# The feed-forward of layer 0 in three fp32r terms, its operands split on the chip, in place of fp32 products

## The chip, the cores and the metric

The kernel runs on one core of one Trainium2 chip. The metric is the device time of one execution in microseconds; the median of three runs is given before the change. The core has five engines with instruction queues of their own: TensorE (PE, matrix products), VectorE (DVE), ScalarE (ACT), GpSimd (POOL) and SyncE (SP, here only a queue for DMAs). They order themselves by semaphores. In the code a wait is `engine.wait_ge(semaphore, count)` and a signal is `.then_inc(semaphore, n)`.

## The reference

Two decoder layers on x of 2 x 512 tokens by 512 features, each sub-layer followed by a residual addition and a layer norm. In order: causal attention, an 8-bit quantised cross-attention, the feed-forward that is changed here, a gated linear recurrence, a second cross-attention, and a mixture of experts. The one that matters:

```python
def _L0_ffn_ref(x, A, B, W, bias):            # A 64 x 16 x 512, B 64 x 512 x 16, W 512 x 512
    TOPK = 4
    vecs = jnp.einsum('arh,bsh->bsar', A, x)              # 64 "arrows" of 16 numbers per token
    arrows = jnp.linalg.norm(vecs, axis=-1)
    _, idx = jax.lax.top_k(arrows, TOPK)
    routes = jax.nn.one_hot(idx, arrows.shape[-1], dtype=x.dtype).sum(-2) / TOPK
    v = jnp.einsum('bsa,bsar->bsr', routes, vecs)
    delta = jnp.einsum('bsa,ajr,bsr->bsj', routes, B, v)
    base = jnp.einsum('bsh,jh->bsj', x, W) + bias
    return base + delta
...
x = _layernorm(x + _L0_ffn_ref(x, L0_ffn_A, L0_ffn_B, L0_ffn_W, L0_ffn_bias), axis=-1)
```

The choice of the four longest arrows is why precision matters in the first product.

## The kernel before, in words

Tokens are worked on in 8 tiles of 128 (TT = 8). x lies twice in the on-chip memory: `x_tok` with tokens on the partitions and `x_feat` with features on the partitions, in FT = 4 blocks of 128. All weights, all activations and the matrix memory (eight banks of 128 x 512 fp32, `bank(i)`) have fixed places by hand; the places of one sub-layer's weights are taken over by those of a later one, so that loads wait until the last reader is done. Each engine's program is written out in order; there is no planner.

Between two sub-layers: TensorE multiplies by the output weights, VectorE adds the result to `x_tok` tile by tile and takes its statistics (`add_tile`, lines 942 to 949), ScalarE takes two square roots (`act_std`), VectorE normalises the 8 tiles (`norm_half`, line 933), TensorE turns each tile (`pe_turn_x`, line 108, four 128 x 128 transposes into bank 6 or 7) and ScalarE copies it into `x_feat` (`act_copy_x`, line 115). GpSimd meanwhile adds the next sub-layer's bias to `x_tok` (`add_bias`, line 1599).

The feed-forward itself, for tile t. TensorE: `linear` of x by A into banks 0 and 1, 2 x 4 products of 128 x 512 ("vecs(t)" below). ScalarE copies the two banks to `ff_vec` (lines 1464, 1465). VectorE squares, sums per arrow, takes the top eight and keeps four, makes `ff_route`, multiplies, sums to v and writes `ff_rv`, routes times v (lines 1128 to 1140, "the chain of VectorE"). TensorE turns `ff_rv` with 8 transposes into banks 2 and 3 (`ff_turn`, line 709, "turn(t)"). ScalarE copies them to `ff_rvt` (lines 1456, 1457). TensorE: `ff_y`, 8 products by B and 4 by W into one bank ("y(t)"). VectorE: `add_tile(2, t)`. TensorE's program in iteration t is vecs(t), turn(t-1), y(t-2). In VectorE's program add_tile(t-2) stands behind the chain of t.

An fp32 product of 128 x 128 by 128 x 512 is one instruction in the code and two rows in the trace. The mixture of experts at the end of this kernel already uses three fp32r terms (high x high, high x low, low x high), with each term one row; `me_xh`, `me_w1h` and `me_w1l` are its operands.

SyncE's queue: the load of `ff_w` waits for the output projection of the cross-attention (`y_made[1]`), then come seven small loads for the recurrence, four weights of the second cross-attention (`ca_wk`, `ca_wv`, `ca_wq`, `ca_wg`), and after `y_made[2]` (the last y of the feed-forward) `ca_wo` and the context `ca_ctx`. `ff_a` and `ff_b` are loaded much earlier.

Of the kernel before, what the change touches and what calls it, by code (L numbers as in the profile page):

```python
# [47 lines left out]
def decoder_program(nc, dram, out):  # L48
    with ExitStack() as ctx:
# [39 lines left out]
        x_normed = [sem(f"x_normed{i}") for i in range(SUB)]  # L89
        x_turned = [sem(f"x_turned{i}") if i not in (3, 6) else None for i in range(SUB)]  # L90
        xf_made = [sem(f"xf_made{i}") if i not in (3, 6) else None for i in range(SUB)]
# [9 lines left out]
        def pe_turn_x(pe, i, src=x_tok):  # L101

            for t in range(TT):
                pe.wait_ge(x_normed[i], t + 1)
                if t >= 2:
                    pe.wait_ge(xf_made[i], t - 1)
# [145 lines left out]
        ff_bias = at("ff_bias", BC + 10, [P, D])  # L252
        ff_load = sem("ff_load")
# [3 lines left out]
        ff_rvt = at("ff_rvt", R + 20, [P, 2, TT, P])  # L257
# [123 lines left out]
        def _(sp):  # L381
# [71 lines left out]
            sp.wait_ge(y_made[1], TT)  # L453
# [51 lines left out]
            for t in range(TT):  # L505
                sp.wait_ge(x_normed[6], t + 1)
# [5 lines left out]
        def _(pe):  # L512
# [82 lines left out]
            for t in range(TT):  # L595
                pe.wait_ge(xf_made[0], t + 1)
# [100 lines left out]
            pe.wait_ge(ff_load, 48)  # L697

            def ff_y(t):
                pe.wait_ge(ff_rvt_made, t + 1)  # L700
                linear(y_bank(2, t), [ff_rvt[:, t % 2, k, :] for k in range(TT)] + cols(x_feat, t * P, (t + 1) * P),
                       cols(ff_b, 0, D) + cols(ff_w, 0, D)).then_inc(y_made[2], 1)
# [25 lines left out]
            pe.wait_ge(xf_made[2], TT)  # L728
# [77 lines left out]
            pe.wait_ge(xf_made[4], TT)  # L806
# [47 lines left out]
            pe.wait_ge(xf_made[5], TT)  # L854
# [63 lines left out]
        def _(dve):  # L918
# [9 lines left out]
            def norm_half(i, half, src, dst, rel=None):  # L928
# [238 lines left out]
            for half in range(2):  # L1167
# [185 lines left out]
        def _(act):  # L1353
# [90 lines left out]
            for hc in range(QC - 2, QC):  # L1444
                if hc == QC - 1:
                    act.wait_ge(qa_of_made, hc)
                qa_take_out(hc)
            act_std(act, 1)
            act_copy_x(act, 1)


            def ff_copy_rv(t):
# [3 lines left out]
                s.copy(ff_rvt[:, t % 2, 0:4, :].rearrange("p a b -> p (a b)"), bank(2)).then_inc(act_step, 1)  # L1456
                s.copy(ff_rvt[:, t % 2, 4:8, :].rearrange("p a b -> p (a b)"), bank(3)).then_inc(ff_rvt_made, 1)
# [128 lines left out]
        def _(pool):  # L1586
# [16 lines left out]
            add_bias(1, qa_pb, x_turned[0], lambda t: t + 1)  # L1603
# [128 lines left out]
```

## Time and profile before

| quantity | value |
|---|---|
| runs | 2068.18, 2061.62, 2067.82 us; median 2067.82 |
| the profiled execution | 2074.42 us, span 2072.5 us |
| granted TensorE clock, mean | 0.929 of full |
| busy: PE, DVE, ACT, POOL | 84%, 59%, 45%, 20% of the span |
| chain that ended last | PE 55%, DVE 17%, issue 8%, ACT 6%, POOL 5%, DMA 5% |

The profiled execution took 6.6 us (0.3%) more than the median. The shares are averages over six sub-layers with different limits. Line numbers in the rows are those of the kernel before. A busy TensorE is not TensorE at its peak: products are pipelined, a row's duration includes the time in the pipeline, and the distance between two starts is what a product costs in a row of products. The clock has two levels in the rows, 1.00 (2.4 GHz) and 0.50 (1.2 GHz).

### The profile page before, as it was taken

How to read it: one execution, taken by the hardware profiler on the slowest of the kernel's cores; microseconds unless marked ns; L12 is line 12 of the kernel's file. 1: busy time of each engine (PE TensorE's matmuls, PEld its weight loads, DVE VectorE, ACT ScalarE, POOL GpSimd, SP SyncE). 2: the span in 40 equal slices, each digit the busy share in tenths (PEclk: the TensorE clock that was granted, in tenths of full speed). 3: DMA queues.
4: the chain of work that ended last, by engine and by line, in shares of the span. 5: the costliest groups of instructions: out<-in, count | busy, mean ns of one | idle time of the engine just before them, and what ended most of it. 6: DMA issues, size and time to landing. Idle time of an engine off the chain costs nothing.

```text
span 2072.5 us, 20885 instructions
## 1 busy us (share of the span) xinstructions
PE 1730.8 (84%) x6864; PEld 885.8 (43%) x6864; DVE 1216.7 (59%) x2631; ACT 923.2 (45%) x1783; POOL 409.7 (20%) x298
## 2 busy tenths in 40 slices
PE   7999989994676677677899877887879888689997
PEld 3466644431333333333444333333334333255885
DVE  1377755594778788776555373455652455433555
ACT  0177720104767677676111231544532555614552
POOL 1000010005767677764200010000000000003000
PEclk9999999995989899889999987989989999979999
DMA  7133320005544444442300101112110111120001
GB/s 290 30 71 74 72 81 0 0 0 142 103 81 107 97 102 87 102 102 57 113 0 0 66 6 46 35 46 75 44 26 0 46 46 40 51 119 1 1 1 41
DMA packets 209338, 124.49 MB, mean 60 GB/s; under 512 B 192848, under 2 KB 192976, under 8 KB 206416
## 3 DMA queue, kind: packets, MB, share of 16 engines
q1 hardware_dynamic: 208944, 118.97, 22.5%
q10 hardware_dynamic: 288, 4.19, 0.6%
q8 instruction: 55, 0.90, 0.2%
q14 instruction: 51, 0.42, 0.1%
HBM read 43.43 MB, written 2.10 MB: 22 GB/s over the span
## 4 chain that ended last, share of the span: by engine, by line
PE 55%; DVE 17%; issue 8%; ACT 6%; POOL 5%; DMA 5%; SPq 3%; POOLq 0%; DVEq 0%; ACTq 0%
PE psum L518 33%; PE psum L803 5%; PE psum L575 4%; POOL qa_rt L1640 3%; PE psum L792 3%; DMA qa_words<-qa_r 2%; ACT qa_r L1412 2%; PE psum L774 2%; PE psum L555 2%; DVE qa_mx L1071 2%; PE psum L564 2%; PE psum L627 1%; DVE ca_rz L1257 1%; PE psum L674 1%; DVE x_tok L933 1%
## 5 line engine op out<-in xcount | busy, mean ns | idle before, releaser
L1412 ACT ACTIVATE qa_r<-psum,qa_nb,qa_sq 128x1024 uint8<-128x1024 f32 (+1 forms) x299 | 320.4, 1076 | 127.4 <-DVE qa_nb L1078 127.0
L627 PE MATMUL psum<-qa_ka,qa_qa 96*128 96x512 bf16 x512 | 171.5, 423 | 130.9 <-ACT qa_r L1412 112.8
L1640 POOL CAST qa_rt<-qa_words 128x2048 bf16<-128x2048 uint8 x128 | 242.3, 1893 | 145.8 <-DMA qa_words<-qa_r 119.1
L1220 DVE TENSOR_REDUCE ca_mx<-psum 128x1 f32<-128x512 f32 x256 | 169.0, 687 | 163.3 <-PE psum L774 161.4
L1065 DVE TENSOR_REDUCE qa_mx<-psum 128x1 f32<-128x1024 f32 x128 | 156.2, 1220 | 19.3 <-PE psum L627 19.0
L774 PE MATMUL psum<-ca_ks,ca_qs 97*128 97x512 f32 x256 | 114.6, 452 | 49.1 <-DMA ca_qs<-ca_qp 32.5
L664 PE MATMUL psum<-qa_rt,qa_v 128*32 128x256 bf16 x1024 | 146.2, 291 | 0.0
L1676 POOL TENSOR_TENSOR me_wgl<-me_wg,me_wgh 128x2048 fp32r<-128x2048 f32 x2 | 9.0, 4503 | 668.3 <-ACT me_wgh L1572 668.3
L792 PE MATMUL psum<-ca_qs,ca_ks 99*128 99x512 f32 x256 | 123.7, 485 | 19.8 <-ACT ca_e_hi L1549 16.7
L627 PEld LDWEIGHTS psum<-qa_ka,qa_qa 96*128 96x128 bf16 x512 | 31.3, 99 | 222.8 <-ACT qa_r L1412 167.5
L1549 ACT ACTIVATE ca_e_lo<-psum 128x512 f32<-128x512 f32 x128 | 73.1, 595 | 117.5 <-PE psum L792 115.5
L664 PEld LDWEIGHTS psum<-qa_rt,qa_v 128*32 128x32 bf16 x1024 | 94.3, 102 | 71.8 <-issue 53.8
L1071 DVE TENSOR_REDUCE qa_mx<-psum 128x1 f32<-128x512 f32 x128 | 87.7, 685 | 57.2 <-PE psum L627 54.2
L1374 ACT ACTIVATE sa_p<-sa_s,sa_nm 128x128 f32<-128x128 f32 (+3 forms) x128 | 72.0, 562 | 67.6 <-DVE sa_nm L1005 66.0
L1059 DVE TENSOR_REDUCE qa_mx<-psum 128x1 f32<-128x512 f32 x128 | 87.1, 681 | 20.9 <-PE psum L627 20.9
L575 PE MATMUL psum<-sa_pt,sa_v 128*32 128x128 f32 x640 | 95.4, 281 | 1.3 <-ACT sa_pt L1382 1.3
L792 PEld LDWEIGHTS psum<-ca_qs,ca_ks 99*128 99x128 f32 x256 | 50.3, 197 | 100.2 <-issue 66.9
L774 PEld LDWEIGHTS psum<-ca_ks,ca_qs 97*128 97x128 f32 x256 | 51.8, 203 | 78.1 <-DMA ca_qs<-ca_qp 34.8
L1344 DVE TENSOR_TENSOR me_u<-psum,me_rq 128x512 f32<-128x512 f32 x64 | 44.3, 692 | 68.2 <-ACT me_rq L1578 68.2
L1549 ACT ACTIVATE ca_e_hi<-psum 128x512 f32<-128x512 f32 x128 | 76.1, 597 | 16.1 <-PE psum L792 14.1
L1005 DVE CUSTOM_DVE_ANT_0 sa_s<-psum,decay 128x128 f32<-128x128 f32 (+3 forms) x128 | 62.7, 490 | 32.3 <-PE psum L555 32.2
L803 PE MATMUL psum<-ca_e_hi,ca_v 128*64 128x512 f32 x256 | 77.7, 721 | 0.4 <-ACT ca_e_hi L1549 0.4
(248 smaller groups left out, 3201.2 us busy)
## 6 DMA issues: line engine op xcount, KB each, us to landing
ca_ks<-ca_kp SPq DMA_DIRECT2D x96, 128.0 KB, 2.3
ca_qs<-ca_qp SPq DMA_DIRECT2D x96, 64.0 KB, 2.0
sa_qs<-sa_high SPq DMA_DIRECT2D x32, 128.0 KB, 2.3
sa_ks<-sa_high SPq DMA_DIRECT2D x32, 128.0 KB, 2.3
qa_ctx<-in_ctx SPq DMA_DIRECT2D x1, 4096.0 KB, 13.6
ca_ctx<-in_ctx SPq DMA_DIRECT2D x2, 2048.0 KB, 10.3
me_w<-in_me_w SPq DMA_DIRECT2D x2, 2048.0 KB, 9.1
x_feat<-in_x_feat SPq DMA_DIRECT2D x2, 1024.0 KB, 8.0
```

The lines of the kernel that those rows point to most:

```text
L518: ins = mm(o, a, b, start=(i == 0), stop=(i == len(lhs) - 1))
L575: ins = mm(bank(6 + b)[h % 4 * HD:h % 4 * HD + HD, t * P:(t + 1) * P], sa_v[:, b * TB + j, h * HD:(h + 1) * HD], sa_pt[:, n % 3, j * P:(j ...
L627: return mm(bank(b), qa_qa[0:3 * HD, h % 2, t, :], qa_ka[0:3 * HD, h % 2, k * 4:k * 4 + 4, :].rearrange("p a b -> p (a b)"), start=True, s ...
L664: ins = mm(bank(7)[o, j * 2 * P:(j + 1) * 2 * P], qa_v[:, k, h * HD:(h + 1) * HD], qa_rt[:, p % 3, k, :], start=(k == 0), stop=(k == KT - 1))
L774: mm(bank(n % 2), ca_qs[0:KA, j, t * P:(t + 1) * P], ca_ks[0:KA, j, c * 512:(c + 1) * 512], start=True, stop=True).then_inc(ca_s, 1)
L792: mm(bank(2 + n % 2), ca_ks[0:KE, j, k * P:(k + 1) * P], ca_qs[0:KE, j, :], start=True, stop=True).then_inc(ca_st, 1)
L803: mm(bank(4 + u % 2)[rows, :], ca_v[:, k, h // 2, h % 2 * HD:h % 2 * HD + 2 * HD], ca_e(n), start=(k < 2), stop=(k >= KB - 2)).then_inc(ca ...
L1065: v.tensor_reduce(qa_mx_at(n, 1), psum[:, b:b + 2, :].rearrange("p a b -> p (a b)"), AX_X, ALU.max).then_inc(qa_max, 1)
L1220: v.tensor_reduce(ca_mx[:, i // 2, i % 2:i % 2 + 1], bank(n % 2), AX_X, ALU.max).then_inc(ca_max, 1)
L1412: return s.activation(qa_r[:, n % 3, key:key + keys], scores, ACT.Exp, bias=qa_nb[:, h % 2, t:t + 1], scale=qa_sq[:, t, h:h + 1], accum_ou ...
L1549: s.activation(ca_e(n), bank(2 + n % 2), ACT.Exp).then_inc(ca_exp, 1)
L1640: g.tensor_copy(qa_rt[:, p % 3, :, n % 2 * P:(n % 2 + 1) * P].rearrange("p (b j) q -> p b j q", j=2), qa_words[:, n % 3, :, :].bitcast(U8) ...
```

## The change

The three products of the feed-forward (x by A, routes times v by B, x by W) take each operand as a high part, rounded to fp32r, and a rest, and add three fp32r terms: high x high, high x rest, rest x high. The parts are made on the chip:

- Weights: ScalarE casts A, W and B to their high parts, GpSimd subtracts these for the rests. TensorE waits for all three (`ff_low`) ahead of the first product.
- x: ScalarE's copy of the turned tile becomes the cast to `ff_xh`; VectorE then subtracts it from the same bank into `ff_xl`. TensorE's turn of tile t waits for VectorE's subtraction of tile t-2, which stands in VectorE's program behind all 8 norms.
- Routes times v: ScalarE's two copies become casts to `ff_rvh`, VectorE subtracts twice per tile (`ff_split_rv`). In VectorE's program the split of tile t-1 stands ahead of the chain of tile t.
- Places: the high parts lie where the second cross-attention's weights were loaded during the feed-forward, so all of those loads now stand behind `y_made[2]`. The load of `ff_w` no longer waits for `y_made[1]`, only for the last product of the quantised attention (`qa_pv`).
- The per-sub-layer semaphores `x_normed`, `x_turned` and `xf_made` become one each, with offsets.

```diff
+        ff_ah = at("ff_ah", WA + 8, [P, FT, ARROWS * RANK], F32R)
+        ff_bh = at("ff_bh", WA + 24, [P, TT, D], F32R)
+        ff_wh = at("ff_wh", BC, [P, FT, D], F32R)
+        ff_al = at("ff_al", WB + 8, [P, FT, ARROWS * RANK], F32R)
...
@@ SyncE
-            sp.wait_ge(y_made[1], TT)
             sp.wait_ge(qa_pv, QT)
             load(ff_w[:, :, :], "ff_w", ff_load)
...
+            sp.wait_ge(y_made[2], TT)
+            load(ca_wv[:, :, :], "ca_wv", ca_load)
             load(ca_wk[:, :, :], "ca_wk", ca_load)
-            load(ca_wv[:, :, :], "ca_wv", ca_load)
             load(ca_wq[:, :, :], "ca_wq", ca_load)
             load(ca_wg[:, :, :], "ca_wg", ca_load)
-            sp.wait_ge(y_made[2], TT)
             load(ca_wo[:, :, :], "ca_wo", ca_load)
@@ TensorE
-            pe.wait_ge(ff_load, 48)
+            pe.wait_ge(ff_low, 3)
+
+            def linear3(o, lhs_high, lhs_low, rhs_high, rhs_low):
+                last = len(lhs_high) - 1
+                for i, (ah, al, bh, bl) in enumerate(zip(lhs_high, lhs_low, rhs_high, rhs_low)):
+                    mm(o, ah, bh, start=(i == 0), stop=False)
+                    mm(o, ah, bl, start=False, stop=False)
+                    ins = mm(o, al, bh, start=False, stop=(i == last))
+                return ins
@@ VectorE
+            for t in range(TT):
+                dve.wait_ge(ff_xh_made, t + 1)
+                o = slice(t * P, (t + 1) * P)
+                v.tensor_tensor(ff_xl[:, :, o], bank(XT0 + t % 2).rearrange("p (f t) -> p f t", f=FT),
+                                ff_xh[:, :, o].bitcast(F32), ALU.subtract).then_inc(xf_made, 1)
+
+            def ff_split_rv(t):
+                dve.wait_ge(ff_rvh_made, 2 * t + 2)
+                if t >= 2:
+                    dve.wait_ge(y_made[2], t - 1)
+                for half in range(2):
+                    o = slice(half * 4, half * 4 + 4)
+                    ins = v.tensor_tensor(ff_rvl[:, t % 2, o, :]..., bank(2 + half), ff_rvh[:, t % 2, o, :]..., ALU.subtract)
+                ins.then_inc(ff_rvt_made, 1)
...
             for t in range(TT):
+                if t >= 1:
+                    ff_split_rv(t - 1)
                 dve.wait_ge(ff_vec_out, t + 1)
@@ ScalarE
+            act.wait_ge(ff_load, 48)
+            for high, x in ((ff_ah, ff_a), (ff_wh, ff_w), (ff_bh, ff_b)):
+                if x is ff_b:
+                    act.wait_ge(qa_of_made, QC)
+                s.copy(high[:, :, :], x[:, :, :]).then_inc(ff_high, 1)
             act_std(act, 1)
-            act_copy_x(act, 1)
+            for t in range(TT):
+                act.wait_ge(x_turned, turned_at[1] + t + 1)
+                s.copy(ff_xh[:, :, t * P:(t + 1) * P], bank(XT0 + t % 2)...).then_inc(ff_xh_made, 1)
@@ GpSimd
+            for i, (x, high, low) in enumerate(((ff_a, ff_ah, ff_al), (ff_w, ff_wh, ff_wl), (ff_b, ff_bh, ff_bl))):
+                pool.wait_ge(ff_high, i + 1)
+                g.tensor_tensor(low[:, :, :], x[:, :, :], high[:, :, :].bitcast(F32), ALU.subtract
+                                ).then_inc(ff_low, 1)
```

How the instructions stand. First TensorE around turn(1) and the beginning of y(0), before:

```order
L518 MATMUL psum<-ff_a,x_feat 128x512 x8
L709 MATMUL psum<-ident,ff_rv 128x128 x8
L518 MATMUL psum<-ff_b,ff_rvt 128x512 x8
L518 MATMUL psum<-ff_w,x_feat 128x512 x4
L518 MATMUL psum<-ff_a,x_feat 128x512 x8
```

The same place now (h and l at a name's end are high part and rest):

```order
L731 MATMUL psum<-ident,ff_rv 128x128 x8
L712 MATMUL psum<-ff_bh,ff_rvh 128x512
L713 MATMUL psum<-ff_bl,ff_rvh 128x512
L714 MATMUL psum<-ff_bh,ff_rvl 128x512
L712 MATMUL psum<-ff_bh,ff_rvh 128x512
```

The order of the steps is the same; every product has become three instructions.

VectorE from the last norms of the sub-layer before to the chain of tile 1, before:

```order
L933 TENSOR_SCALAR x_tok<-x_tok,meanvar,rstd 128x512 x4
L1124 MEMSET ff_norm 128x4
L1128 TENSOR_TENSOR ff_sq<-ff_vec 128x1024
...
L1140 TENSOR_TENSOR ff_rv<-ff_route,ff_v 128x1024
L1128 TENSOR_TENSOR ff_sq<-ff_vec 128x1024
```

And now:

```order
L958 TENSOR_SCALAR x_tok<-x_tok,meanvar,rstd 128x512 x4
L1152 TENSOR_TENSOR ff_xl<-psum,ff_xh 128x4x128 x8
L1167 MEMSET ff_norm 128x4
L1173 TENSOR_TENSOR ff_sq<-ff_vec 128x1024
...
L1185 TENSOR_TENSOR ff_rv<-ff_route,ff_v 128x1024
L1162 TENSOR_TENSOR ff_rvl<-psum,ff_rvh 128x512 x2
L1173 TENSOR_TENSOR ff_sq<-ff_vec 128x1024
```

Eight subtractions came in behind the norms, and two behind each chain and ahead of the next one.

## Rows read from the trace of the kernel before

**Rows 1.** The page: the chain that ended last, by engine.
```profile
PE 55%; DVE 17%; issue 8%; ACT 6%; POOL 5%; DMA 5%; SPq 3%; POOLq 0%; DVEq 0%; ACTq 0%
```
**Rows 2.** The same chain in time order: start us, us, what.
```profile
1041.38 1.09 PE psum L709 x8
1042.47 17.17 PE psum L518 x40
...
1143.86 20.62 PE psum L518 x48
```
**Rows 3.** Windows: stretch, length, busy us of PE, PEld, DVE, ACT, POOL, clock, DMA share, GB/s.
```profile
1041.00:1164.00 123.00, 122.67 (x329) 57.39 (x328) 56.59 (x82) 13.69 (x27) 0.00 (x0) 1.00 0.00 0
```
**Rows 4.** Groups by line and form, PE: xcount, busy us, mean ns, idle before.
```profile
L518 PE MATMUL psum<-ff_a,x_feat 128*128 128x512 f32 x128 | 56.3, 593 | 1.3 <-ACT ff_vec L1465 1.3
L518 PE MATMUL psum<-ff_b,ff_rvt 128*128 128x512 f32 x128 | 56.3, 592 | 0.0
...
L518 PE MATMUL psum<-ff_w,x_feat 128*128 128x512 f32 x64 | 28.8, 592 | 0.0
```
**Rows 5.** Timeline of PE: start us, us, operation, idle before and its releaser.
```profile
1904.66 0.39 PE L518 MATMUL psum<-me_xh,me_w1l 128*128 128x512 f32 x1
...
1906.93 0.39 PE L518 MATMUL psum<-me_xl,me_wgh 128*128 128x512 f32 x1
```
**Rows 6.** Timeline of PE at the feed-forward's entry, and after the recurrence.
```profile
1009.39 5.02 PE L108 MATMUL psum<-ident,x_tok 128*128 128x128 f32 x24 [2.44 <-DVE x_tok L933]
...
1016.93 7.03 PE L518 MATMUL psum<-ff_a,x_feat 128*128 128x512 f32 x16
1025.22 7.10 PE L518 MATMUL psum<-ff_a,x_feat 128*128 128x512 f32 x16 [1.25 <-ACT ff_vec L1465]
...
1197.84 20.76 PE L518 MATMUL psum<-ca_wv,ca_ctx 128*128 128x512 f32 x48
```
**Rows 7.** Timeline of DVE: norms, one chain, one addition from a bank.
```profile
1008.79 1.92 DVE L933 TENSOR_SCALAR x_tok<-x_tok,meanvar,rstd 128x512 f32<-128x512 f32 x4
...
1010.83 5.55 DVE L933 TENSOR_SCALAR x_tok<-x_tok,meanvar,rstd 128x512 f32<-128x512 f32 x4
...
1025.18 1.23 DVE L1128 TENSOR_TENSOR ff_sq<-ff_vec 128x1024 f32<-128x1024 f32 x1 [8.78 <-ACT ff_vec L1465]
...
1031.81 1.23 DVE L1140 TENSOR_TENSOR ff_rv<-ff_route,ff_v 128x1024 f32<-128x1024 f32 x1
...
1052.88 0.69 DVE L947 TENSOR_TENSOR x_tok<-psum,x_tok 128x512 f32<-128x512 f32 x1 [2.83 <-PE psum L518]
```
**Rows 8.** Timeline of ACT: the last copy of the attention, the four copies of a tile.
```profile
977.73 0.58 ACT L1432 COPY qa_os<-psum 32x512 f32<-32x512 f32 x1 [6.21 <-issue]
...
1059.68 0.59 ACT L1464 COPY ff_vec<-psum 128x512 f32<-128x512 f32 x1 [16.10 <-PE psum L518]
...
1061.11 0.62 ACT L1457 COPY ff_rvt<-psum 128x512 f32<-128x512 f32 x1
```
**Rows 9.** Lines 1572, 1676 and 1599: duration in ns, least, median, most.
```profile
L1572 ACT CAST me_w1h<-me_w x2: 1882/1882/1882, 1878.8 to 1885.7; 128x2048 fp32r<-128x2048 f32 x2
...
L1676 POOL TENSOR_TENSOR me_w1l<-me_w,me_w1h x2: 4503/4503/4503, 1880.8 to 1887.7; 128x2048 fp32r<-128x2048 f32 x2
...
L1599 POOL TENSOR_TENSOR x_tok<-x_tok,ff_bias x8: 1268/1360/1460, 1010.6 to 1019.9; 128x512 f32<-128x512 f32 x8
```
**Rows 10.** Timeline of POOL: its first work after 975.9.
```profile
1010.60 10.59 POOL L1599 TENSOR_TENSOR x_tok<-x_tok,ff_bias 128x512 f32<-128x512 f32 x8 [34.68 <-PE psum L108]
```
**Rows 11.** DMA issues: KB, median us from issue to landing.
```profile
ca_ctx<-in_ctx SPq DMA_DIRECT2D x1, 2048.0 KB, 9.5
ff_w<-in_ff_w SPq DMA_DIRECT2D x1, 1024.0 KB, 4.9
```
**Rows 12.** Windows of one microsecond: the clock is the third value from the end.
```profile
1010.00:1011.00 1.00, 1.00 (x7) 0.96 (x5) 0.96 (x4) 0.45 (x1) 0.41 (x1) 0.50 1.01 426
1013.00:1014.00 1.00, 0.86 (x7) 0.66 (x7) 1.00 (x2) 0.79 (x2) 1.00 (x2) 1.00 1.19 321
1246.00:1247.00 1.00, 1.00 (x2) 0.33 (x1) 0.00 (x0) 0.00 (x0) 0.00 (x0) 0.50 0.00 0
1249.00:1250.00 1.00, 1.00 (x4) 0.33 (x2) 0.00 (x0) 0.00 (x0) 0.00 (x0) 1.00 0.00 0
```

More of the change, by code:

```diff
@@ L88, in decoder_program @@
         var_made, std_made = sem("var_made"), sem("std_made")
-        x_normed = [sem(f"x_normed{i}") for i in range(SUB)]
-        x_turned = [sem(f"x_turned{i}") if i not in (3, 6) else None for i in range(SUB)]
-        xf_made = [sem(f"xf_made{i}") if i not in (3, 6) else None for i in range(SUB)]
+        x_normed, x_turned, xf_made = sem("x_normed"), sem("x_turned"), sem("xf_made")
+        normed_at = [TT * i for i in range(SUB)]
+        turned_at = [0, TT, 2 * TT, None, 3 * TT, 4 * TT]
         bias_in = [sem(f"bias_in{i}") if i not in (3, 4, 5, 6) else None for i in range(SUB)]
@@ L694, in _ @@
             pe_turn_x(pe, 1)
-            pe.wait_ge(ff_load, 48)
+            pe.wait_ge(ff_low, 3)
[6 more added lines that the diff above has]
+                return ins
             def ff_y(t):
                 pe.wait_ge(ff_rvt_made, t + 1)
-                linear(y_bank(2, t), [ff_rvt[:, t % 2, k, :] for k in range(TT)] + cols(x_feat, t * P, (t + 1) * P),
-                       cols(ff_b, 0, D) + cols(ff_w, 0, D)).then_inc(y_made[2], 1)
+                a, b = t * P, (t + 1) * P
+                linear3(y_bank(2, t),
+                        [ff_rvh[:, t % 2, k, :] for k in range(TT)] + cols(ff_xh, a, b),
+                        [ff_rvl[:, t % 2, k, :] for k in range(TT)] + cols(ff_xl, a, b),
+                        cols(ff_bh, 0, D) + cols(ff_wh, 0, D), cols(ff_bl, 0, D) + cols(ff_wl, 0, D)
+                        ).then_inc(y_made[2], 1)
             def ff_turn(t):
@@ L1121, in _ @@
             add_and_norm(1)
+            for t in range(TT):
[7 more added lines that the diff above has]
+                    dve.wait_ge(y_made[2], t - 1)
+                for half in range(2):
+                    o = slice(half * 4, half * 4 + 4)
+                    ins = v.tensor_tensor(ff_rvl[:, t % 2, o, :].rearrange("p a b -> p (a b)"), bank(2 + half),
+                                          ff_rvh[:, t % 2, o, :].rearrange("p a b -> p (a b)").bitcast(F32),
+                                          ALU.subtract)
+                ins.then_inc(ff_rvt_made, 1)
             step(v.memset(ff_norm[:, ARROWS:], -1.0))
             for t in range(TT):
+                if t >= 1:
+                    ff_split_rv(t - 1)
                 dve.wait_ge(ff_vec_out, t + 1)
@@ L1144, in _ @@
                     add_tile(2, t - 2)
+            ff_split_rv(TT - 1)
             add_tile(2, TT - 2)
@@ L1455, in ff_copy_rv @@
                     act.wait_ge(y_made[2], t - 1)
[L1456 to L1457 removed]
+                s.copy(ff_rvh[:, t % 2, 0:4, :].rearrange("p a b -> p (a b)"), bank(2)).then_inc(ff_rvh_made, 1)
+                s.copy(ff_rvh[:, t % 2, 4:8, :].rearrange("p a b -> p (a b)"), bank(3)).then_inc(ff_rvh_made, 1)
             for t in range(TT + 1):
```

52 lines of the change are left out of this document (31 added, 21 removed).

## The prediction

> **What bounds the kernel now.** I read the page's chain first: TensorE carries 55% of it [rows 1], so a change to its products can count. Then the same chain in the feed-forward's stretch. From turn(1) at 1041.38 it is TensorE alone: eight transposes, 40 rows of products, and so on, to two y's of 48 rows that begin at 1143.86 and end at 1164.48 [rows 2]. The window says the same: 122.67 of 123 us busy at full clock, VectorE at 56.59 [rows 3]. Ahead of that, from the first product at 1016.93 [rows 6], the stage waits for a latency: vecs(0), ScalarE's copies, VectorE's chain, twice. So the stage has two regimes: a start of 24.45 us (1016.93 to 1041.38) set by latencies, and 123.1 us set by the products. Together 147.55.
>
> **What a product costs.** Before: 128 + 128 + 64 rows [rows 4] are 320, two per product, so 160 products. 40 rows take 17.17 us [rows 2], 0.429 a row, 0.858 a product. After: three rows of fp32r. The distance in the mixture of experts: from 1904.66 to 1906.93 there are ten starts, 0.227 each, with new weights each time, as here [rows 5]. Three make 0.682, so a product saves 0.176 and 160 save 28.2 us if nothing else holds TensorE. Bounds for a row: 0.227, and above it 0.429, the fp32 row of the same shape, which I keep only as a rival's.
>
> A tile of 20 products costs 13.65 instead of 17.17; with the turn (0.88: from 1041.38 to 1042.47 less overlap, as 18.05 from turn to turn is 17.17 + 0.88) 14.53 instead of 18.05.
>
> **Is VectorE still in time?** Its chain lasts from 1025.18 to 1033.04, 7.86 us [rows 7]. Two subtractions from a bank are new. The nearest row is the addition from a bank, also one bank and one on-chip input of 512: 0.69 [rows 7]; bounds 0.6 and 1.39, the latter a VectorE operation that meets GpSimd [rows 7]. Count from the end of vecs(t): ScalarE's four copies begin 0.2 later and take 2.05 (1059.68 to 61.11 + 0.62 [rows 8]); then two subtractions, 1.45; then the chain: vecs(t)'s end + 11.7. TensorE comes to turn(t) 0.88 + 36 x 0.227 (y, 8.19) + 24 x 0.227 (vecs, 5.46) = 14.5 after the same moment. So TensorE stays the bound with 2.8 to spare; even 1.39 per subtraction leaves 1.4. Before, the chain did not stand behind turn(t-1) at all.
>
> **The start.** It gets longer although its products get shorter, because the split of tile 0 is now ahead of tile 1's chain. With S the first product: vecs(0) 5.5; ScalarE's copies and signals 1.2; chain(0) 7.9; so turn(0) at S + 14.6; turn 0.9; ScalarE's casts 1.2 to 1.3; two subtractions 1.5; chain(1) 7.9: turn(1) at S + 26.2. TensorE does vecs(2) meanwhile and idles 5.2. Before it was 24.45: 1.8 lost.
>
> **The rest.** turn(1) to turn(6): 5 x 14.53 = 72.7, before 5 x 18.05 = 90.3. Turn(6) to turn(7) has no vecs between: TensorE would need 0.88 + 8.19 = 9.1, but VectorE's 11.7 rules, before 11.2. Then turn(7) and two y's: 0.88 + 16.38 = 17.3, before 21.5. Sum 26.2 + 72.7 + 11.7 + 17.3 = 127.9 against 147.5: 19.6 saved.
>
> **The entry.** VectorE normalises 8 tiles from 1008.79 to 1016.38 [rows 7]. The first four take 1.92, the last four 5.55, because GpSimd adds the bias there, one tile 1.3 [rows 9, 10]: 1.39 per norm. Now TensorE can turn only tiles 0 and 1 until VectorE has subtracted tile 0, so GpSimd has two tiles to add, not four, beside the norms: they end about 1014.5 (two collisions of about 0.9 fewer). Then xl(0) to 1015.3, and from here on a ring: turn, ScalarE's cast, VectorE's subtraction, 0.56 (half of a turn's eight transposes and the pipeline's end) + 0.59 + 0.69 and signals, 2.15 per two tiles (bounds 1.4, which is VectorE's own pace, and 2.6). Three rounds and the second turn of the last: the first product at 1020.9, against 1016.93: 4.0 lost. That leaves 15.6.
>
> **The weights' splits.** ff_w is issued when the last value product is done (about 977.6, ScalarE reads that bank at 977.73 [rows 8]) and lands 4.9 later [rows 11]: 982.6. ScalarE's cast of 2048 columns is 1.88 [rows 9]; from it and the 0.59 of 512 columns [rows 8], 4096 take about 3.6. GpSimd's subtraction of 2048 takes 4.50, of 4096 about 8.8 (1.27 at 512 [rows 9]). So GpSimd works 986.3 to 995.1, 999.6 and 1008.4; it was idle from 975.9 to 1010.60 [rows 10]. ScalarE is done by 992 and is first needed for the root at 995. Cost nothing, by 0.4 us of slack at VectorE's first norm (below) and 12 at TensorE's first product. If that cover goes, see the third rival.
>
> **The moved loads.** Five weights and the context, 7 MB, and two small ones now follow y(7). The context landed 9.5 after its issue behind ca_wo, 3 MB in 9.5 [rows 11], so 7 MB take 22 to 25 us. TensorE wants them when the recurrence is over, 1197.84 - 1164.48 = 33.4 after y(7) [rows 6]. Cost nothing, 8 to spare. The merged semaphores count the same events in the same order: nothing.
>
> **The clock.** Before, an idle 2.44 ahead of the turns [rows 6] was followed by level 0.50 at 1010 and 1.00 at 1013 [rows 12]; likewise 0.50 at 1246, one microsecond into products after 8.9 idle, 1.00 at 1249. Some 3.3 us of products at half pace lose 1.65. New gaps: the ring (TensorE idle about 4 us, then half idle), which also makes turns longer: 2.05; the 5.2 ahead of turn(1): 1.8; the 2.6 ahead of turn(7): 1.65 at an even chance, 0.85. Sum 4.7, bounds 0 and 6.5. I take 4.6, since both rows of such a gap show the fall.
>
> **Sum.** 19.6 - 4.0 - 4.6 = 11.0 us saved. From the profiled execution: 2074.4 - 11.0 = 2063.4. That execution was 6.6 above the median of the runs; from the median: 2067.8 - 11.0 = 2056.8.
>
> **A rule weighed at the entry.** The norms beside GpSimd's bias took 1.39 each, those without it 0.48 [rows 7]: about one bias tile of waiting per norm. The Trainium skill ("SBUF — State Buffer", "Who interferes with whom") says that VectorE in a two-port mode and GpSimd hold the port pair for a whole instruction and the other waits. The trace agrees at 1.3 us instructions; no row shows it at 8.8 us. By that page, GpSimd's last subtraction, if still running at 1008.8, holds the first norm back to its end.
>
> **Rivals.**
> - *The clock stays up* (12%). TensorE's gaps are short, and 0.50 was read twice only, each time behind another kind of gap. Then 15.6 are saved: 2052.2.
> - *GpSimd is late* (12%). The mechanism of the entry: one VectorE norm stopped by a 8.8 us subtraction. If ff_w lands 5 us late, or VectorE slows the splits, all of the entry shifts by as much: 3 to 6 us, 2060 to 2063. For: the slack is 0.4. Against: ff_w travels alone, and VectorE's work from 983 to 1008 reads one bank and one on-chip input.
> - *VectorE becomes the bound* (4%). Only if the subtractions take over 2 us each; at 2.5 a tile costs 15.5, seven tiles lose 7: 2064.
> - *The fp32r row is dearer here* (4%). The break-even is 0.286 a row; at 0.35 the products cost 160 x (1.05 - 0.858) = 31 more and the kernel is slower, about 2105. Against: the rows of the experts have the same shape and 0.227.
> - *The loads are late: slower than before* (4%). Place: TensorE's first product of ca_wv. It decides once the 7 MB take over 33.4 us, and the kernel is slower once they take over 44.4, below 165 GB/s: at 50 us it is 2073. Against: the rows' 3 MB in 9.5.
>
> **Numbers.** The forecast has 64%, 2056.8, its own range 2051 to 2062. The range for 8 in 10 takes in the first rival and most of the second and the 6.6 us by which single runs differ: 2046 to 2066. A measurement can tell 0.3%, 6.2 us, from no change. Faster, below 2061.6: nearly all of the forecast (0.62), the first rival, half of the late GpSimd and a little: 0.81. Within 0.3%: 0.13. Slower: 0.06.
>
> **What would show it.** Right: rows of L712 to L714 0.227 apart; turn to turn 14.5; a gap of about 5 ahead of the second turn; first product at about 1021 with eight ff_xl subtractions just ahead; clock 0.50 around it; ff_bl ended before the first norm; ca_wv's products not waiting for a DMA. Wrong: TensorE waiting for VectorE in every tile, a norm of several us, or fp32r rows over 0.25 apart.

## The result and the profile after

| | before | after |
|---|---|---|
| median of 20 runs | 2069.85 us | 2062.20 us |
| lowest to highest | 2058.73 to 2077.45 | 2055.39 to 2079.57 |
| ratio | | 0.9965, 95% interval 0.995 to 0.9981 |
| profiled execution, its span | 2074.42, 2072.5 | 2079.57, 2077.5 |

The change makes the kernel faster by 7.2 us (3.9 to 10.3 by the interval), against 11.0 forecast. The profiled execution after happens to be the slowest of its twenty and longer than the one before, so the two spans can't be subtracted. What can be compared is the stretch that the change touches. I measure it from the first product of the output projection ahead of the feed-forward (`qa_wp`) to VectorE's addition of its last y, and call it **the stretch** from here on. Before it is 979.22 to 1164.57, 185.35 us; after 987.25 to 1162.95, 175.70 us: 9.65 less.

The page after, its span, busy times and chain by engine (the last answers [rows 1]):

```profile
span 2077.5 us, 21240 instructions
...
PE 1724.0 (83%) x7024; PEld 926.0 (45%) x7024; DVE 1228.4 (59%) x2655; ACT 932.6 (45%) x1786; POOL 431.6 (21%) x301
...
PE 54%; DVE 18%; issue 9%; ACT 6%; POOL 5%; DMA 5%; SPq 3%; POOLq 0%; DVEq 0%; ACTq 0%
```

TensorE's share of the chain went from 55 to 54%. GpSimd has 22 us more, the weights' three subtractions.

The timeline of TensorE after, at the entry and in the start (it answers [rows 6]; start us, us, operation, idle before and its releaser):

```profile
1017.42 1.97 PE L108 MATMUL psum<-ident,x_tok 128*128 128x128 f32 x8 [2.44 <-DVE x_tok L958]
1023.23 1.94 PE L108 MATMUL psum<-ident,x_tok 128*128 128x128 f32 x8 [3.84 <-DVE ff_xl L1152]
1025.81 1.94 PE L108 MATMUL psum<-ident,x_tok 128*128 128x128 f32 x8 [0.64 <-DVE ff_xl L1152]
...
1029.99 0.78 PE L712 MATMUL psum<-ff_ah,ff_xh 128*128 128x512 f32 x1
...
1031.41 0.63 PE L712 MATMUL psum<-ff_ah,ff_xh 128*128 128x512 f32 x1
1031.84 0.63 PE L713 MATMUL psum<-ff_al,ff_xh 128*128 128x512 f32 x1
...
1036.49 0.39 PE L713 MATMUL psum<-ff_al,ff_xh 128*128 128x512 f32 x1
1036.72 0.39 PE L714 MATMUL psum<-ff_ah,ff_xl 128*128 128x512 f32 x1
...
1046.91 1.10 PE L731 MATMUL psum<-ident,ff_rv 128*128 128x128 f32 x8 [2.18 <-DVE ff_rv L1185]
...
1058.25 1.93 PE L731 MATMUL psum<-ident,ff_rv 128*128 128x128 f32 x8 [3.13 <-DVE ff_rv L1185]
...
1143.87 1.97 PE L731 MATMUL psum<-ident,ff_rv 128*128 128x128 f32 x8 [2.14 <-DVE ff_rv L1185]
```

The reader sees four things. Turns of x come in pairs 2.58 us apart, each pair released by a subtraction (L1152). The first products are 0.43 apart (1031.41 to 1031.84), the later ones 0.23: half clock, then full. And TensorE is idle ahead of three turns of routes times v (L731), always for VectorE's `ff_rv`. Between turn(1) and turn(6) there is no idle time; the chain there (answers [rows 2]) has the turns 14.5 apart, where they were 18.05:

```profile
1074.62 0.87 PE psum L731 x8
1089.13 0.87 PE psum L731 x8
1103.63 0.87 PE psum L731 x8
1118.15 0.88 PE psum L731 x8
```

Windows after, the four parts of the stretch (columns as in [rows 3]): entry, start, turn(1) to turn(6), rest.

```profile
987.25:1029.99 42.74, 35.18 (x97) 18.13 (x97) 22.52 (x42) 14.81 (x13) 30.29 (x10) 0.85 0.11 37
1029.99:1058.25 28.26, 21.69 (x82) 16.76 (x80) 17.68 (x25) 4.99 (x10) 2.08 (x2) 0.86 0.00 1
1058.25:1132.48 74.23, 74.23 (x340) 61.92 (x341) 51.13 (x75) 9.29 (x18) 0.00 (x0) 0.98 0.00 1
1132.48:1162.95 30.47, 28.22 (x125) 23.06 (x123) 13.07 (x21) 3.32 (x7) 0.00 (x0) 0.94 0.00 1
```

The last value but two is the granted clock. From the first product on it was 1.00 throughout before; now it is 0.86, 0.98 and 0.94. In the entry it went from 0.95 to 0.85.

### The profile page after: what moved, and what is told of

Read it like the earlier page. It is cut to its first block, busy times and chain, and to the rows that moved or that the text cites. A ratio compares the mean times of both kernels' runs of the same rounds, so it can differ in the third digit from the quotient of the medians.

```text
span 2077.5 us, 21240 instructions
## 1 busy us (share of the span) xinstructions
PE 1724.0 (83%) x7024; PEld 926.0 (45%) x7024; DVE 1228.4 (59%) x2655; ACT 932.6 (45%) x1786; POOL 431.6 (21%) x301
## 4 chain that ended last, share of the span: by engine, by line
PE 54%; DVE 18%; issue 9%; ACT 6%; POOL 5%; DMA 5%; SPq 3%; POOLq 0%; DVEq 0%; ACTq 0%
PE psum L527 27%; PE psum L828 5%; PE psum L584 4%; POOL qa_rt L1694 3%; PE psum L817 3%; PE psum L799 2%; ACT qa_r L1458 2%; DMA qa_words<-qa_r 2%; PE psum L564 2%; DVE qa_mx L1096 2%; PE psum L573 2%; PE psum L712 2%; PE psum L714 1%; PE psum L713 1%; PE psum L636 1%
## 5 line engine op out<-in xcount | busy, mean ns | idle before, releaser
L673 PEld LDWEIGHTS psum<-qa_rt,qa_v 128*32 128x32 bf16 x1024 | 94.5, 102 | 72.7 <-issue 55.1
## 6 DMA issues: line engine op xcount, KB each, us to landing
ca_ctx<-in_ctx SPq DMA_DIRECT2D x2, 2048.0 KB, 14.5
```

The costliest lines, as they stand in the source:

```text
L673: ins = mm(bank(7)[o, j * 2 * P:(j + 1) * 2 * P], qa_v[:, k, h * HD:(h + 1) * HD], qa_rt[:, p % 3, k, :], start=(k == 0), stop=(k == KT - 1))
```

## The experiments

All kernels are read in the stretch, since most of what scatters in the whole time lies outside it. The kernels from "loads moved only" to "entry interleaved", but for the change itself, were executed once; each stretch comes from one profiled execution. The two profiles of the change differ by 0.06, but "loads moved only" is 2.3 longer than the kernel before, though the engines run the same instructions in it. So a difference below some 2 us is credited to an edit only where the rows show its place. The time from the last y's addition to the end of the span was 902.9 and 907.9 in the two profiles whose feed-forward is in fp32, and lay between 903.0 and 914.6 in the eleven others.

| kernel | first product after stretch begins | first product to turn(1) | turn(1) to turn(6) | stretch |
|---|---|---|---|---|
| before | 37.71 | 24.45 | 90.27 | 185.35 |
| loads moved only | 39.06 | 25.44 | 90.26 | 187.69 |
| the change | 42.74 | 28.26 | 74.23 | 175.70 |
| the change again | 42.73 | 28.25 | 74.24 | 175.64 |
| four terms | 42.74 | 30.07 | 95.28 | 202.81 |
| one term | 42.73 | 25.07 | 60.39 | 149.76 |
| gaps filled | 42.02 | 27.75 | 72.59 | 171.31 |
| GpSimd late | 50.89 | 28.10 | 75.31 | 184.82 |
| split behind the chain | 42.70 | 24.46 | 74.20 | 169.41 |
| entry interleaved | 35.98 | 34.31 | 74.58 | 175.41 |
| both | 35.99 | 29.01 | 72.58 | 165.64 |
| both, reordered | 35.98 | 28.23 | 73.43 | 165.69 |
| reordered, filled | 36.00 | 25.78 | 75.09 | 164.92 |

(The rest of a stretch is turn(6) to the last addition.)

### A fourth term: what does a row of products cost?

```diff
                     mm(o, ah, bl, start=False, stop=False)
+                    mm(o, al, bl, start=False, stop=False)
                     ins = mm(o, al, bh, start=False, stop=(i == last))
```

> The changed kernel with a fourth term (rest x rest) in every product of the feed-forward, so 160 more products of 0.227 us. Read in the stretch from the first product of the output projection ahead of the feed-forward to VectorE's addition of its last y; it is 185.4 us before the change and 175.7 after. Theory (TensorE bounds from turn(1) on, at 0.227 a row): turn to turn goes from 14.5 to 19.05, the two last y's cost 5.4 more, vecs(0) 3.4 more at the low clock, the gap ahead of turn(7) closes; the stretch gets 28 to 32 longer, 204 to 208. Rival (a latency between VectorE and ScalarE sets the pace): the gaps swallow most of it, under 10 longer.

Measured: 202.81, 27.1 longer. Turn to turn is 19.03 to 19.10, here two in its timeline:

```profile
1069.24 1.03 PE L732 MATMUL psum<-ident,ff_rv 128*128 128x128 f32 x8
1088.27 1.04 PE L732 MATMUL psum<-ident,ff_rv 128*128 128x128 f32 x8
```

19.03 less 14.51 is 4.52 for 20 rows, 0.226 each. TensorE and the row's 0.227 set the pace of the middle part; the rival with under 10 falls. The stretch stayed 1 us below the expected range for two reasons. The first product to turn(1) grew by 1.8 and not by 3.4, since again only ten rows of vecs(0) were 0.43 apart and the added ones ran at full clock. And two falls of the clock went away: turn(1) to turn(2) is 19.10, like the later ones, where the change has 16.21 against 14.51, and from turn(7) to the end 22.95 is 0.88 and 96 rows of 0.227 and the pipeline's end, at full clock. Ahead of turn(1) TensorE had idled 2.92 all the same, and the eight transposes took 1.09, as at full clock:

```profile
1050.14 1.09 PE L732 MATMUL psum<-ident,ff_rv 128*128 128x128 f32 x8 [2.92 <-DVE ff_rv L1186]
```

### One term: how near is VectorE?

```diff
-                    mm(o, ah, bh, start=(i == 0), stop=False)
-                    mm(o, ah, bl, start=False, stop=False)
-                    ins = mm(o, al, bh, start=False, stop=(i == last))
+                    ins = mm(o, ah, bh, start=(i == 0), stop=(i == last))
```

> The changed kernel with one term (high x high) in place of three; all casts, subtractions and waits stay, the output has the precision of one fp32r product. Theory: TensorE needs only some 5.4 us a tile, so VectorE's ring (two subtractions, chain, turn, casts) sets the pace. Its period is 11.6 us, or about 12.5 if TensorE then stays at the low clock; the stretch of 175.7 falls to 144 to 150. Rival (VectorE was already the bound): turn to turn stays at 14.5 and the stretch falls by less than 10.

Measured: 149.76, at the upper end of what the theory gave. Turns are 12.2 apart, once 11.58:

```profile
1052.20 1.97 PE L729 MATMUL psum<-ident,ff_rv 128*128 128x128 f32 x8 [5.03 <-DVE ff_rv L1183]
1064.40 1.97 PE L729 MATMUL psum<-ident,ff_rv 128*128 128x128 f32 x8 [4.37 <-DVE ff_rv L1183]
1076.61 1.35 PE L729 MATMUL psum<-ident,ff_rv 128*128 128x128 f32 x8 [3.67 <-DVE ff_rv L1183]
```

The eight transposes take 1.97 at the low clock and 1.35 where it rises in between, and the period was 11.58 behind the shorter ones (1076.61 to 1088.19). So VectorE's ring has a period of 11.6 to 12.2, and the change's 14.5 leaves it 2.3 to 2.9: TensorE is the bound, but not by much. By an estimate from these numbers, a tile of 16 products would take TensorE 0.88 + 16 x 0.68 = 11.8, so going below 16 of the 20 would bring nothing.

### Fillers in TensorE's gaps: what does the clock cost?

```diff
+        def pe_fill(b, n):
+            for k in range(n):
+                nc.tensor.matmul(bank(b), qa_wp[:, k % FT, 0:P], qa_wp[:, k % FT, :], start=True, stop=True)
...  (in pe_turn_x of the feed-forward)
+                if fill and t == 0:
+                    pe_fill(3, 2)
+                if fill and t == 2:
+                    pe_fill(3, 4)
...  (in ff_turn)
+                if t in (0, 1, TT - 1):
+                    pe.wait_ge(xf_made, turned_at[1] + TT)
+                    pe_fill(6, {0: 2, 1: 3}.get(t, 2))
```

> The changed kernel with products whose results nobody reads in TensorE's gaps: 2 ahead of x's first turn, 4 behind its second, 2, 3 and 2 ahead of the turns of tiles 0, 1 and 7 of routes times v (fp32, 0.86 us each). Theory (the clock falls behind the gaps and costs about 7 us here: 1.3 in the ring of the entry, 2.1 in vecs(0), 1.9 behind turn(1), 1.8 behind turn(7)): granted clock 1.00 there, and the stretch of 175.7 falls to 169 to 172, less what the fillers overrun. Rival (the clock costs nothing, the waits do): 175 to 178, longer by the overruns.

Measured: 171.31, 4.4 less, by doing more. In TensorE's timeline the fillers (L103) stand ahead of turn(1), whose eight transposes now take 1.09 instead of 1.93:

```profile
1038.23 2.73 PE L103 MATMUL psum<-qa_wp 128*128 128x512 f32 x6
1043.15 1.09 PE L742 MATMUL psum<-ident,ff_rv 128*128 128x128 f32 x8 [2.19 <-DVE ff_rv L1196]
```

Two of its windows, in the ring of the entry and behind turn(1):

```profile
1013.00:1014.00 1.00, 0.54 (x3) 0.40 (x3) 0.66 (x2) 0.59 (x1) 1.00 (x2) 0.50 0.00 0
1044.00:1045.00 1.00, 1.00 (x7) 0.84 (x6) 0.00 (x0) 0.72 (x2) 0.00 (x0) 1.00 0.00 0
```

Behind turn(1) the clock held: turn(1) to turn(2) is 14.59 instead of 16.21, and turn(7) to the end 17.56 instead of 19.08. That is 3.1 us of the 4.4. In the ring, whose gaps I had left, it fell all the same (0.50 above), so vecs(0) still began at half speed and only 1.2 came back ahead of turn(1). Until it fell, the ring ran at full clock, and its rounds were 2.12 and 2.14 apart, where the change has 2.58:

```profile
1009.37 1.23 PE L116 MATMUL psum<-ident,x_tok 128*128 128x128 f32 x8 [1.26 <-DVE ff_xl L1163]
1011.49 1.69 PE L116 MATMUL psum<-ident,x_tok 128*128 128x128 f32 x8 [0.89 <-DVE ff_xl L1163]
1013.63 2.12 PE L116 MATMUL psum<-ident,x_tok 128*128 128x128 f32 x8 [0.46 <-DVE ff_xl L1163]
```

The rival, that the clock costs nothing, falls.

### GpSimd 8.9 us later: does a norm wait for it?

```diff
+        ff_spare = at("ff_spare", R, [P, TT, D])
...
+                if x is ff_b:
+                    g.tensor_tensor(ff_spare[:, :, :], x[:, :, :], high[:, :, :].bitcast(F32), ALU.subtract)
                 g.tensor_tensor(low[:, :, :], x[:, :, :], high[:, :, :].bitcast(F32), ALU.subtract
```

> The changed kernel with GpSimd's subtraction of ff_b done once more, into a spare place, ahead of the real one: 8.87 us more on GpSimd, whose last subtraction then ends about 1025.4 in the trace's terms, 8.6 after VectorE's first norm would begin and 4.6 ahead of TensorE's first product. Theory (a norm cannot run beside a GpSimd instruction and waits for its whole length): the first norm is held for about 8.5 us and the stretch of 175.7 becomes 183 to 185. Rival (they share and only slow each other a little): the subtraction is over before the first product, the stretch stays at 175.5 to 178.

Measured: 184.82, 9.1 longer, which is all but 0.5 of the gain. The first product came 8.15 later; another 1.1 stood between turn(1) and turn(2), 17.28 instead of 16.21, where the clock was low for longer. GpSimd's last subtraction, the first turn of x (which waits for the first norm) and the first product:

```profile
1005.35 8.81 POOL L1727 TENSOR_TENSOR ff_bl<-ff_b,ff_bh 128x4096 fp32r<-128x4096 f32 x1
...
1014.50 1.97 PE L108 MATMUL psum<-ident,x_tok 128*128 128x128 f32 x8 [10.59 <-DVE x_tok L959]
...
1027.06 0.78 PE L713 MATMUL psum<-ff_ah,ff_xh 128*128 128x512 f32 x1
```

And VectorE's first four norms, 10.06 us together where the change has 1.91:

```profile
1005.75 10.06 DVE L959 TENSOR_SCALAR x_tok<-x_tok,meanvar,rstd 128x512 f32<-128x512 f32 x4
```

The subtraction ends at 1014.16, and the first turn starts 0.34 later, 38.3 into the stretch, where it is 30.2 in the change; the first product comes 12.9 after the subtraction's end, so it was not that wait that held it. The norm waited until the instruction of GpSimd was over. The Trainium skill ("SBUF — State Buffer", "Who interferes with whom") says that a VectorE instruction in a two-port mode, which `tensor_scalar` can enter, and one of GpSimd shut each other out for a whole instruction; the row of 8.8 us agrees. In the change itself the margin is 0.3 us:

```profile
1007.65 8.87 POOL L1724 TENSOR_TENSOR ff_bl<-ff_b,ff_bh 128x4096 fp32r<-128x4096 f32 x1
...
1016.82 1.91 DVE L958 TENSOR_SCALAR x_tok<-x_tok,meanvar,rstd 128x512 f32<-128x512 f32 x4
```

### The moved loads alone

```diff
-            load(ca_wk[:, :, :], "ca_wk", ca_load)
...  (wv, wq, wg as well)
             sp.wait_ge(y_made[2], TT)
+            load(ca_wv[:, :, :], "ca_wv", ca_load)
+            load(ca_wk[:, :, :], "ca_wk", ca_load)
...
```

> The kernel before with one part of the change: ca_wv, ca_wk, ca_wq and ca_wg are loaded behind y_made[2]. Theory (7 MB land some 17 us after y(7), in the changed kernel's trace they did, and are wanted 33 after): the time from the addition of the last y to the first product of ca_wv stays at 33.3 us and the stretch of 185.4 us stays. Rival (loads in a bunch hold back the recurrence or the first ca_wv product): 36 us or more there.

Measured: stretch 187.69 instead of 185.35, and from its end to the first ca_wv product 34.3 instead of 33.3. The rows give other reasons than the loads: all of the difference ahead of y(7) stands before any moved load is issued. Behind the stretch they show the clock, first in this kernel, then in the kernel before at the same place:

```profile
1172.00:1173.00 1.00, 0.76 (x7) 0.72 (x8) 1.00 (x3) 0.06 (x1) 0.00 (x0) 1.00 0.97 410
1174.00:1175.00 1.00, 1.00 (x7) 1.00 (x6) 1.00 (x3) 0.22 (x2) 0.00 (x0) 0.50 0.97 401
...
1168.00:1169.00 1.00, 0.69 (x7) 0.63 (x7) 0.96 (x4) 0.68 (x3) 0.00 (x0) 1.00 1.20 483
```

TensorE had idled 2.44 there in both; before, the clock stayed at 1.00, here it fell to 0.50 behind the gap, and the turns took 1.1 us more. So one gap of the same length brings a fall in one execution and not in another.

The 2.3 in the stretch have two causes. In 1.4 of them the clock was at 0.50 a second time, from the last turn of x into vecs(0): 0.4 in the turn, 1.0 in vecs(0). The other 0.9 is VectorE's: its eight norms lasted from 1011.80 to 1020.32, 8.5 where the kernel before has 7.6, and the first four took 2.89 instead of 1.92:

```profile
1011.80 2.89 DVE L933 TENSOR_SCALAR x_tok<-x_tok,meanvar,rstd 128x512 f32<-128x512 f32 x4
```

Here the first turn of x ran at full clock, so GpSimd could begin with the bias 1.34 after the first norm began, not 1.81, and met one norm more. That a faster TensorE makes VectorE wait longer is read from these two traces, not tried by an edit.

In the changed kernel the loads had landed in good time:

```profile
ca_ctx<-in_ctx SPq DMA_DIRECT2D x1, 2048.0 KB, 17.4
```

### The split behind the chain

```diff
             for t in range(TT):
-                if t >= 1:
-                    ff_split_rv(t - 1)
                 dve.wait_ge(ff_vec_out, t + 1)
...
                                 ).then_inc(ff_rv_made, 1)
+                if t >= 1:
+                    ff_split_rv(t - 1)
                 if t >= 2:
                     add_tile(2, t - 2)
```

> The changed kernel with VectorE's split of routes times v for tile t-1 behind the chain of tile t, not ahead of it. Theory (the longer start and the gap ahead of turn(7) come from that order): first product to turn(1) falls from 28.3 to about 26.3, its gap from 3.1 to 1.2, turn(6) to turn(7) from 11.4 to 9.3; with the clock falls that those gaps bring, the stretch of 175.7 becomes 168 to 172. Rival (the order only moves the wait, since turn(t) needs the split of t-1 as well): both steps stay within 0.5 and the stretch at 175 to 176.

Measured: 169.41, 6.3 less. Of these, 1.5 are not the edit's: they stand in vecs(0), ahead of every moved instruction, where the clock rose after some two rows and not after ten:

```profile
1018.13 0.63 PE L713 MATMUL psum<-ff_al,ff_xh 128*128 128x512 f32 x1
1018.55 0.50 PE L714 MATMUL psum<-ff_ah,ff_xl 128*128 128x512 f32 x1
1018.90 0.40 PE L712 MATMUL psum<-ff_ah,ff_xh 128*128 128x512 f32 x1
```

TensorE waits 2.48 ahead of turn(1), now for the split:

```profile
1032.95 1.10 PE L731 MATMUL psum<-ident,ff_rv 128*128 128x128 f32 x8 [2.19 <-DVE ff_rv L1183]
1042.01 1.33 PE L731 MATMUL psum<-ident,ff_rv 128*128 128x128 f32 x8 [2.48 <-DVE ff_rvl L1162]
```

First product to turn(1) is 24.46 (I had said 26.3; 1.5 of the difference is that clock, since turn(0) came after 15.4 and not 16.9), turn(6) to turn(7) 10.52 instead of 11.39 (I had said 9.3: the split in front of turn(7) is 1.3 of VectorE's time that I left out), and behind it the clock held, 17.53 to the end. So the order brought 4.8: 2.3 ahead of turn(1), 0.9 ahead of turn(7), and 1.55 behind it, where the clock did not fall. The rival falls.

### The entry interleaved, both, and two more orders

In the interleaved entry, x's turns 2 to 7 with their casts and subtractions stand in pairs in iterations 0 to 2:

```diff
+            ff_turn_x(0)
+            ff_turn_x(1)
             pe.wait_ge(ff_low, 3)
...  (TensorE, behind vecs(t); ScalarE and VectorE alike behind the copies and the chain)
+                if t < 3:
+                    ff_turn_x(2 * t + 2)
+                    ff_turn_x(2 * t + 3)
```

> The changed kernel with x's turns 2 to 7 (TensorE), their casts (ScalarE) and subtractions (VectorE) moved in pairs into the first three iterations of the feed-forward, behind vecs(t), the copies of vecs(t) and the chain of tile t. Theory (the ring of the entry delays the first product by 7 us, and the turns fit into gaps): first product at 36 after the first product of ff's forerunner, against 42.7; the stretch of 175.7 becomes 169 to 172, since two turns fall into TensorE's bound part and GpSimd's bias tiles may now meet VectorE's chain. Rival (the work is only moved, VectorE is the bound at the start): first product at 36, but turn(1) keeps its place and the stretch stays over 174.

Measured: 175.41. The first product came 6.7 earlier and turn(1) at the same distance from the start of the stretch (70.3 against 71.0): the rival. Two rows of TensorE say why:

```profile
1026.90 1.92 PE L708 MATMUL psum<-ident,x_tok 128*128 128x128 f32 x8 [3.28 <-DVE ff_xl L1163]
...
1041.43 1.94 PE L708 MATMUL psum<-ident,x_tok 128*128 128x128 f32 x8 [5.46 <-DVE ff_xl L1163]
```

A turn of x waits for a subtraction that VectorE has behind its chain, and in TensorE's queue turn(0) and then turn(1) of routes times v stand behind it, for which VectorE's next chain waits.

> Both rearrangements together. Theory: the two gains are in different places and add up: a stretch of 163 to 168, and against the kernel before a ratio of about 0.990 (20 us). Rival (both pay for the same gap ahead of turn(1)): 168 to 171, ratio 0.992 or more.

Here the split is behind the chain as well. Measured: stretch 165.64, ratio 0.9901 (0.9879 to 0.9922), faster than both kernels. The theory's number was right, but not its reason: alone the entry gave 0.3 and the split 6.3 (4.8 without the clock in vecs(0)), together 10.1. Turn(0) comes 19.76 behind the first product in the interleaved entry as in both, but turn(1) follows it after 14.55 there and after 9.25 here: with the next chain no longer waiting for turn(t-1), the earlier first product gets through.

In the reordered one, the x pairs of iterations 1 and 2 stand behind the work on routes times v on TensorE, ScalarE and VectorE.

> Both rearrangements as before, and x's turns, casts and subtractions of the second and third iteration now stand behind those of routes times v. Theory (in the run before, turn(0) of routes times v came 4.4 us later than without the moved turns, 19.8 against 15.4 behind the first product, because TensorE stood at a turn of x whose bank VectorE frees only behind its chain): turn(0) back at 15.4 to 16, turn(1) at 26 instead of 29.0; the stretch of 165.6 becomes 162 to 163.5; ratio to the kernel before 0.989. Rival (VectorE's work up to turn(1) is the same and sets it): turn(1) at 28 to 29, stretch 165 to 166.

Measured: 165.69, ratio 0.9913 (0.989 to 0.9937). Turn(0) is at 17.7 and turn(1) at 28.2: the rival's numbers, no gain. VectorE works without a break from its first chain up to the split that releases turn(1). When that chain begins depends on vecs(0), which took 8.0 here, in part at the low clock. And the 0.8 that turn(1) came earlier was lost behind it, where the last pair of x's turns, 0.9, now stands.

```diff
+            pe_fill(3, 2)
             ff_turn_x(0)
             ff_turn_x(1)
+            pe_fill(3, 4)
...  (in ff_turn)
+                if t == 0:
+                    pe_fill(4, 2)
+                if t == TT - 1:
+                    pe_fill(6, 1)
```

> The same with unread products in the gaps: 2 ahead of x's first turn, 4 behind its second, 2 ahead of turn(0) and 1 ahead of turn(7) of routes times v. Theory (without a gap the clock stays up, and vecs(0) no longer starts at half speed): vecs(0) takes 5.5 instead of 7.8, the turns of x 0.9 less; the stretch is 2 to 4 shorter than without the fillers. Rival (start of the stage is set by VectorE, which does not gain from TensorE's clock): within 1.5 of the run without fillers.

Measured: 164.92, ratio 0.9898 (0.9873 to 0.9923). Its first product at 1013.06 was followed by the next turns of x at 1018.61: vecs(0) took 5.55, as at full clock, and turn(1) came 2.4 earlier. So it was not VectorE's work alone that set turn(1). Most of that was given back at once: TensorE then idled longer ahead of turn(1), 3.06 and not 1.42, where I had no filler, and the clock fell: turn(1) to turn(2) is 17.05 instead of 15.42.

```profile
1013.06 0.47 PE L726 MATMUL psum<-ff_ah,ff_xh 128*128 128x512 f32 x1 [1.27 <-DVE ff_xl L1176]
1018.61 1.03 PE L708 MATMUL psum<-ident,x_tok 128*128 128x128 f32 x8
...
1038.84 1.84 PE L749 MATMUL psum<-ident,ff_rv 128*128 128x128 f32 x8 [3.06 <-DVE ff_rvl L1189]
```

The net 0.8 is within the rival's 1.5. The ratios of the last three orders overlap, so which is best stays open; each is faster than the change, whose interval they don't touch.

### The change again

No edit.

> The changed kernel once more, for a second profile and a ratio beside the others on one chip. Theory (the stretch is fixed but for the phase of the clock; the rest of the program is what scatters): stretch 174.5 to 177 whatever the whole time is, ratio to the kernel before 0.994 to 0.998. Rival (the change makes later sub-layers slower): from the last y's addition to the end again over 914 us, against 907.9 before.

Measured: stretch 175.64, ratio 0.9963 (0.9944 to 0.9981), median 2063.84 of 12 runs; span 2061.3, against 2077.5 in the first profile, with a stretch 0.06 apart. From the last addition to the end it took 911.2, where the first had 914.6; two profiles of fp32 kernels had 902.9 and 907.9, and others with the change's loads and terms 903.0 to 914.1. Whether the change costs a microsecond or two there is not settled by so few; it could lie between 9.65 in the stretch and 7.2 by the ratio, but the ratio's interval takes in both. The 9.65 is itself not firm: against the other profile whose feed-forward is in fp32, 187.69, it would be 12.0.

## Why the prediction was right, and where it was not

The sign was right, and so was the mechanism, the places where time is gained and lost; the size was 11.0, too large for the 7.2 measured (3.9 to 10.3), and 9.65 to 12.0 in the stretch. The time, 2062.2, is 5.4 above the 2056.8 forecast, in the range for 8 in 10 (2046 to 2066), but 0.2 above the forecast's own range and 0.6 above the line that the prediction drew for "faster". Of the 5.4, 2.0 is the base, since three runs gave 2067.82 where twenty gave 2069.85. The other 3.4 or so is size. The time alone would also fit the rival of the late GpSimd (2060 to 2063); the rows exclude it, since the subtraction ended at 1016.52, ahead of the first norm at 1016.82.

| step | forecast | after | before |
|---|---|---|---|
| a product in three rows | 0.682 | 0.68 | 0.858 |
| turn to turn | 14.53 | 14.51 | 18.05 |
| first product later by | 4.0, and 0.4 for the clock | 5.03 | |
| first product to turn(1) | 26.2, and 1.65 for the clock | 28.26 | 24.45 |
| turn(1) to turn(6) | 72.7, and 1.8 for the clock | 74.23 | 90.27 |
| turn(6) to turn(7) | 11.7 | 11.39 | 11.17 |
| turn(7) to the last addition | 17.3, and 0.85 for the clock | 19.08 | 21.75 |

- **What a product costs**: right, and tried by the fourth term, 0.226 a row.
- **Is VectorE still in time**: right. Subtractions took 0.69 each as assumed, `ff_rv` was in time in the middle, and the one-term kernel put the spare at 2.3 to 2.9 where I had 2.8.
- **The start**: right, to 0.4. That it gets longer although its products get shorter is what "split behind the chain" turned round. The gap ahead of turn(1) was 3.1 where I had 5.2: the clock fell behind turn(0) too, and eight rows of vecs(2) were 0.43 apart. That fall cost nothing, as it only filled idle time.
- **The entry**: the ring was there and of the right kind, but mis-sized: 2.58 us per pair instead of 2.15, because TensorE was at the low clock throughout and two turns take 1.94 there. At full clock the filled kernel shows 2.12 and 2.14. The norms ended at 1022.5, 35.2 into the stretch, as forecast (1014.5 less 979.22 is 35.3). First product 0.6 later than with my 0.4 for the clock.
- **The weights' splits**: right, with 0.3 us to spare where I had 0.4. That a margin so thin held is in part luck; the "GpSimd late" run priced the second rival at 8.15 of entry for 8.9 us more on GpSimd, near what "shifts by as much" says.
- **The moved loads**: right that they cost nothing; the last landed after 17.4 us, where I had 22 to 25, and was wanted after 33.
- **The clock**: the term that was too small. I took 4.6; counted from the rows it is about 7. For the ring and what follows it I had 2.05, and it was 3.4: ring 1.3 against my own pace for it (two rounds 0.43 longer each, and the last pair of turns), vecs(0) 2.1 (ten rows 0.43 apart). Behind turn(1) it was 1.7 (16.21 less 14.51) for 1.8. Behind turn(7) it was 1.8 for 0.85, since I had given that gap an even chance. The fall came in both profiles of the change, at the same places. The filled kernel got 4.4 of it back.

Added up by the table, the steps with their clock gave a stretch of 174.3 and it is 175.7: 0.6 at the entry, 0.4 in the start, 0.9 behind turn(7), less 0.6 in between. What is left between 9.65 and 7.2 is within the interval and not explained by any run; nor can one say how much of the forecast's 11.0 was missed in the stretch, as long as the two fp32 profiles differ there by 2.3.

## What to carry to other kernels

Where products in three fp32r terms take the place of fp32, the gain is the difference of the distances between starts, 3 x 0.227 against 0.858 us for 128 x 128 by 128 x 512 here, and only where TensorE has no idle time; what has to be weighed against it is the splitting, which lands on engines that were off the path and on the latency of the first tiles. Place a split behind the work that the next tile waits for, not ahead of it: that order alone was worth 4.8 us of 175.7. And a gap of some 2 us in TensorE's work can cost that much again through the clock, though it does not every time, so the gaps are to be counted when a change makes TensorE faster.

## What the runs showed of the hardware

- A VectorE norm (one tensor in, one out, both in on-chip memory) waited for the end of a GpSimd subtraction of 8.8 us: four norms took 10.06 us where they take 1.91 alone; additions and subtractions of VectorE from a matrix bank ran beside GpSimd at their usual 0.69.
- A gap of 2.44 us in TensorE's work was followed by clock 0.50 in one profile (loads moved only) and by 1.00 in another (before), at the same place and with the same instructions; it made 1.1 us there. Behind 2.14 us it fell (the change, turn(7)), behind 2.92 it did not (four terms, turn(1)). It is one source of the scatter between executions.
- Work that nobody reads made the kernel faster: with six fillers of 0.86 us at the entry and seven in three gaps the stretch was 4.4 us shorter, 3.1 of them where the clock now held.
